# Attention step: division on POOL by head, rotary products from PSUM, squares on ScalarE, key norm after the rotation

## What was changed

The inverse row sums are computed in two parts, three heads early and the last head after its exponential, and POOL multiplies the probabilities head by head instead of VectorE. The copy of the projections out of PSUM is gone except for the new value rows; the cosine and sine products of the queries and the key are made by VectorE straight from PSUM, and POOL adds them in one pass of 640 elements. ScalarE squares each head with an accumulated sum, where one pass of squares and a reduction on VectorE did so before. The norm of the key is applied by ScalarE to the rotated key. The list of events and the order of VectorE's output split follow.

```diff
@@ -637,13 +637,13 @@
         raw = [sb(f"raw{p}", [128, WC]) for p in two]
-        qkv = sb("qkv", [128, WP])
+        vn = [sb(f"vn{p}", [128, D]) for p in two]
         sq = sb("sq", [128, (G + 1) * D])
...
         rms = [sb(f"rms{p}", [128, G + 1]) for p in two]
-        q_cos, q_sin, q_rot = (sb(n, [128, G * D]) for n in ("q_cos", "q_sin", "q_rot"))
-        k_cos, k_sin, k_rot = (sb(n, [128, D]) for n in ("k_cos", "k_sin", "k_rot"))
+        qk_cos, qk_sin, qk_rot = (sb(n, [128, (G + 1) * D]) for n in ("qk_cos", "qk_sin", "qk_rot"))
+        k_rot = sb("k_rot", [128, D])
         qt_hi, qt_lo = (sb(n, [128, G * S], F32R) for n in ("qt_hi", "qt_lo"))
@@ -695,9 +695,8 @@
                 if st.has(0, STEPS) and st.has(2, STEPS):
+                    sp.wait_ge(ev["q_parts"], st.past())
                     sp.wait_ge(ev["k_parts"], st.past())
-                    sp.wait_ge(ev["q_sin_out"], st.past())
-                    sp.wait_ge(ev["q_cos_out"], st.past())
                     st.hold()
@@ -723,7 +722,7 @@
-                    pe.wait_ge(ev["k_sum"], st.past())
+                    pe.wait_ge(ev["k_rot_out"], st.past())
                     pe.wait_ge(ev["q_lo"], st.past())
@@ -789,6 +788,7 @@
                             pe.wait_ge(ev["sq_out"], st.past(1))
+                            pe.wait_ge(ev["k_parts"], st.past(1))
                         else:
@@ -828,10 +828,10 @@
                 if st.has(1, STEPS):
-                    pe.wait_ge(ev["q_sum"], st.past(1))
+                    pe.wait_ge(ev["qk_sum"], st.past(1))
                     pe.wait_ge(ev["pt_lo_out3"], st.past(-1))
                     for h in heads:
-                        last = nc.tensor.transpose(ring[1][:, h * S:(h + 1) * S], q_rot[:, h * D:(h + 1) * D], ident[:, :])
+                        last = nc.tensor.transpose(ring[1][:, h * S:(h + 1) * S], qk_rot[:, h * D:(h + 1) * D], ident[:, :])
                     last.then_inc(ev["q_put"], 1)
@@ -880,22 +880,36 @@
                 if st.has(1, STEPS):
                     act.wait_ge(ev["proj"], st.past(1))
-                    act.wait_ge(ev["q_cos_out"], st.past())
-                    act.wait_ge(ev["q_sin_out"], st.past())
-                    act.wait_ge(ev["k_parts"], st.past())
-                    act.wait_ge(ev["v_out"], st.past())
-                    nc.scalar.copy(qkv[:, :], slot[i0][:, 0:WP]).then_inc(ev["qkv_out"], 1)
-                    act.wait_ge(ev["ss_out"], st.past())
-                    nc.scalar.activation(sq[:, :], slot[i0][:, 0:(G + 1) * D], ACT.Square).then_inc(ev["sq_out"], 1)
+                    act.wait_ge(ev["v_out"], st.past(-1))
+                    nc.scalar.copy(vn[i1][:, :], slot[i0][:, WP - D:WP]).then_inc(ev["vn_out"], 1)
+                    act.wait_ge(ev["ms"], st.past())
+                    nc.scalar.activation(sq[:, G * D:(G + 1) * D], slot[i0][:, G * D:(G + 1) * D], ACT.Square,
+                                         accum_out=ssum[:, G:G + 1]).then_inc(ev["sq_k"], 1)
                 if st.has(-1, STEPS):
                     probs_hi(0)
+                if st.has(1, STEPS):
+                    act.wait_ge(ev["q_parts"], st.past(1))
+                    for h in heads:
+                        last = nc.scalar.activation(sq[:, h * D:(h + 1) * D], slot[i0][:, h * D:(h + 1) * D], ACT.Square,
+                                                    accum_out=ssum[:, h:h + 1])
+                    last.then_inc(ev["sq_out"], 1)
+                def key_scale():
+                    act.wait_ge(ev["qk_sum"], st.past(1))
+                    act.wait_ge(ev["rms_out"], st.past(1))
+                    act.wait_ge(ev["kn_put"], st.past())
+                    nc.scalar.activation(k_rot[:, :], qk_rot[:, G * D:(G + 1) * D], ACT.Copy,
+                                         scale=rms[i1][:, G:G + 1]).then_inc(ev["k_rot_out"], 1)
...
                         act.wait_ge(ev["pt_put4"], st.past(-2))
-                        act.wait_ge(ev["rs"], st.past(-2))
+                        act.wait_ge(ev["rs_late"], st.past(-2))
                     nc.scalar.activation(prob[i0][:, h, :], score[h % 2][:, :], ACT.Exp, bias=nbias[:, h:h + 1],
@@ -905,6 +919,8 @@
                         exps(kt - 2)
+                    if st.has(1, STEPS) and kt == 2:
+                        key_scale()
                 if st.has(1, STEPS):
@@ -923,23 +939,17 @@
-                    pool.wait_ge(ev["qkv_out"], st.past(1))
-                    pool.wait_ge(s_rope[st.parity(1)], st.loads(1))
-                    nc.gpsimd.tensor_tensor(q_cos[:, :].rearrange("p (h d) -> p h d", h=G),
-                                            qkv[:, 0:G * D].rearrange("p (h d) -> p h d", h=G),
-                                            rope[i1][:, 0:D].unsqueeze(1).to_broadcast([128, G, D]),
-                                            ALU.mult).then_inc(ev["q_cos_out"], 1)
-                    pool.wait_ge(ev["ss_out"], st.past(1))
+                    pool.wait_ge(ev["k_parts"], st.past(1))
+                    pool.wait_ge(ev["q_put"], st.past())
+                    pool.wait_ge(ev["k_rot_out"], st.past())
+                    nc.gpsimd.tensor_tensor(qk_rot[:, :], qk_cos[:, :], qk_sin[:, :], ALU.add).then_inc(ev["qk_sum"], 1)
+                    pool.wait_ge(ev["sq_out"], st.past(1))
                     pool.wait_ge(ev["exp3"], st.past(-1))
...
                     nc.gpsimd.tensor_tensor(rms[i1][:, :], rms[i1][:, :], half_neg[:, :], ALU.pow).then_inc(ev["rms_out"], 1)
-                    pool.wait_ge(ev["q_sin_out"], st.past(1))
-                    pool.wait_ge(ev["q_put"], st.past())
-                    nc.gpsimd.tensor_tensor(q_rot[:, :], q_cos[:, :], q_sin[:, :], ALU.add).then_inc(ev["q_sum"], 1)
                 if st.has(0, CHUNKS - AHEAD):
@@ -947,17 +957,30 @@
                     pool.sem_inc(ev["w_lo_out"], 1)
+                if st.has(0, STEPS):
+                    for h in heads:
+                        if h == 0:
+                            pool.wait_ge(ev["rs_early"], st.past())
+                            st.hold()
+                        if h == G - 1:
+                            pool.wait_ge(ev["rs_late"], st.past())
+                            st.hold()
+                        last = nc.gpsimd.tensor_scalar(prob[i0][:, h, :], prob[i0][:, h, :], rsum[:, h:h + 1], 1.0,
+                                                       ALU.mult, ALU.mult)
+                    last.then_inc(ev["norm"], 1)
                 if st.has(1, STEPS):
...
                     pool.wait_ge(ev["pv4"], st.past(-1))
+                    pool.wait_ge(ev["vn_out"], st.past(1))
                     st.hold()
                     nc.gpsimd.tensor_copy(v_hi[i1][:, 0:CT, :], kv[i1][:, :, D:2 * D])
-                    nc.gpsimd.tensor_copy(v_hi[i1][:, CT, :], qkv[:, WP - D:WP]).then_inc(ev["v_hi_out"], 1)
+                    nc.gpsimd.tensor_copy(v_hi[i1][:, CT, :], vn[i1][:, :]).then_inc(ev["v_hi_out"], 1)
                     pool.wait_ge(ev["v_hi_out"], st.past(1))
...
                                             v_hi[i1][:, 0:CT, :].bitcast(F32), ALU.subtract)
-                    nc.gpsimd.tensor_tensor(v_lo[i1][:, CT, :], qkv[:, WP - D:WP],
+                    nc.gpsimd.tensor_tensor(v_lo[i1][:, CT, :], vn[i1][:, :],
                                             v_hi[i1][:, CT, :].bitcast(F32), ALU.subtract).then_inc(ev["v_out"], 1)
@@ -978,41 +1001,42 @@
-                ending = not st.has(1, STEPS)
-                if st.has(-2, STEPS) and ending:
+                if st.has(-1, STEPS):
+                    dve.wait_ge(ev["exp3"], st.past(-1))
+                    nc.vector.reciprocal(rsum[:, G - 1:G], psum_row[i1][:, G - 1:G]).then_inc(ev["rs_late"], 1)
+                if st.has(-2, STEPS):
                     output_lo()
-                if st.has(-1, STEPS):
-                    dve.wait_ge(ev["exp3"], st.past(-1))
-                    nc.vector.reciprocal(rsum[:, :], psum_row[i1][:, :]).then_inc(ev["rs"], 1)
-                    dve.wait_ge(ev["rs"], st.past(-1))
-                    for h in heads:
-                        last = nc.vector.tensor_scalar(prob[i1][:, h, :], prob[i1][:, h, :], rsum[:, h:h + 1], None, ALU.mult)
-                    last.then_inc(ev["norm"], 1)
                 if st.has(0, STEPS):
...
                     nc.vector.tensor_tensor(kt_lo[:, 0:L], ring[0][:, :], kt_hi[:, 0:L].bitcast(F32), ALU.subtract).then_inc(ev["kc_lo"], 1)
-                if st.has(-2, STEPS) and not ending:
-                    output_lo()
-                if st.has(0, STEPS):
                     dve.wait_ge(ev["kn_hi"], st.past())
...
+                    half = D // 2
                     dve.wait_ge(s_rope[st.parity(1)], st.loads(1))
-                    dve.wait_ge(ev["qkv_out"], st.past(1))
-                    dve.wait_ge(ev["q_sum"], st.past())
-                    qs = q_sin[:, :].rearrange("p (h d) -> p h d", h=G)
```

(62 more changed lines are left out.)

## The computation

```python
def _L1_cond_ref(x, Wq, Wk, Wv, Wo, q_norm_w, k_norm_w, k_cache, v_cache, block_table, cache_seqlens):
    D, HQ, HK = (128, 32, 8)
    ...
    q = jnp.einsum('bsd,ed->bse', x, Wq).reshape(bsz, seqlen, HQ, D)
    k = jnp.einsum('bsd,ed->bse', x, Wk).reshape(bsz, seqlen, HK, D)
    v = jnp.einsum('bsd,ed->bse', x, Wv).reshape(bsz, seqlen, HK, D)
    q = _rmsnorm(q, q_norm_w)
    k = _rmsnorm(k, k_norm_w)
    pos = cache_seqlens[:, None] + jnp.arange(seqlen)[None, :]
    q = _rope(q, pos)
    k = _rope(k, pos)
    ...
    k_all = jnp.concatenate([kc, k], axis=1)
    v_all = jnp.concatenate([vc, v], axis=1)
    ...
    scores = jnp.einsum('bqhd,bkhd->bhqk', q, k_all) * SCALE
    scores = jnp.where(valid[:, None, None, :], scores, -1e+30)
    probs = jax.nn.softmax(scores, axis=-1)
    o = jnp.einsum('bhqk,bkhd->bqhd', probs, v_all)
    o = o.reshape(bsz, seqlen, HQ * D)
    return jnp.einsum('bse,de->bsd', o, Wo)

x = x + _L0_ffn_ref(_L0_cond_ref(x, ...), ...)
x = x + _L1_ffn_ref(_L1_cond_ref(x, ...), ...)
```

## Where the time went without the edit

| | |
|---|---|
| time, median of 3 runs | 1382.06 us (1380.61 to 1387.44) |
| span of the profiled execution | 1373.2 us |
| PE busy | 1268.1 us, 92% of the span |
| DVE busy | 1205.4 us, 88% |
| ACT busy | 718.9 us, 52% |
| POOL busy | 629.1 us, 46% |
| two steps of attention, 36.00 us from 636 us on | PE 34.67, DVE 33.64, ACT 20.55, POOL 17.10 us; granted clock 1.00 |

### One profiled run, no edit

The page is one execution under the profiler, slowest core; times in us unless marked ns, Lnnn a source line. Parts: engine busy times, 40 slices in busy tenths (PEclk is TensorE's granted clock), DMA queues, the critical chain, the costliest instruction groups (busy, mean ns, idle before and its releaser), DMA issues. The chain is left out here.

```text
span 1373.2 us, 31676 instructions
## 1 busy us (share of the span) xinstructions
PE 1268.1 (92%) x7192; PEld 1059.4 (77%) x7192; DVE 1205.4 (88%) x2426; ACT 718.9 (52%) x1378; POOL 629.1 (46%) x643
## 2 busy tenths in 40 slices
PE   5986899999999999999999999999999999999876
PEld 2755788888888888888888888888888888888654
DVE  5656899999999999999999999999999999999656
ACT  3223555555555555655555555555555655555442
POOL 3354454444444544444455444445444444454036
PEclk9997999999999999999999999999999999999999
DMA  6784333333333333333233333332333333332012
GB/s 241 279 296 136 100 108 111 111 110 113 114 97 92 111 110 111 110 115 109 94 99 110 110 110 113 115 97 92 110 111 111 110 115 110 93 98 68 1 31 93
DMA packets 97722, 156.57 MB, mean 114 GB/s; under 512 B 21913, under 2 KB 54810, under 8 KB 96674
## 3 DMA queue, kind: packets, MB, share of 16 engines
q1 hardware_dynamic: 97698, 156.30, 35.6%
HBM read 145.71 MB, written 10.51 MB: 114 GB/s over the span
## 5 line engine op out<-in xcount | busy, mean ns | idle before, releaser
L860 ACT CAST pt_hi<-ring 128x512 fp32r<-128x512 f32 x320 | 186.9, 585 | 315.0 <-PE ring L770 315.0
L899 ACT ACTIVATE prob<-score,nbias,rms 128x640 f32<-128x640 f32 x256 | 236.3, 923 | 86.1 <-DVE nbias L1038 79.7
L974 DVE TENSOR_TENSOR pt_lo<-ring,pt_hi 128x512 fp32r<-128x512 f32 x320 | 217.9, 681 | 14.1 <-ACT pt_hi L860 8.3
L770 PE MATMUL ring<-ident,prob 128*128 128x128 f32 x1280 | 192.9, 274 | 27.4 <-DVE kt_lo L994 27.4
L955 POOL CAST v_hi<-kv 128x512 fp32r<-128x512 f32 x64 | 39.2, 613 | 381.0 <-issue 381.0
L770 PEld LDWEIGHTS ring<-ident,prob 128*128 128x128 f32 x1280 | 154.1, 140 | 73.1 <-issue 35.1
L1034 DVE CUSTOM_DVE_ANT_0 score<-slot,mask 128x640 f32<-128x640 f32 x256 | 207.9, 812 | 0.3 <-PE slot L800 0.3
L990 DVE TENSOR_SCALAR prob<-prob,rsum 128x640 f32<-128x640 f32 x256 | 201.0, 846 | 2.3
L154 PE MATMUL slot<-w_hi,x1ts 128*128 (+1 forms) x512 | 179.1, 350 | 3.0 <-PEq L182 3.0
L156 PE MATMUL slot<-w_hi,x1ts 128*128 (+1 forms) x512 | 173.1, 338 | 0.0
L155 PE MATMUL slot<-w_lo,x1ts 128*128 (+1 forms) x512 | 173.0, 338 | 0.0
(11 more groups left out here) (157 smaller groups left out, 2768.4 us busy)
## 6 DMA issues: line engine op xcount, KB each, us to landing
kv<-in_kv SPq DMA_DIRECT2D x1024, 32.0 KB, 1.6
x1ts<-x1t_scratch SPq DMA_DIRECT2D x64, 512.0 KB, 3.4
mask<-mask_scratch SPq DMA_DIRECT2D x64, 320.0 KB, 3.8
raw<-in_weights SPq DMA_DIRECT2D x63, 320.0 KB, 3.9
rope<-rope_scratch SPq DMA_DIRECT2D x64, 256.0 KB, 3.8
wc<-in_adapter_w SPq DMA_DIRECT2D x8, 1024.0 KB, 5.5
x1t_scratch<-x1t SPq DMA_DIRECT2D x8, 512.0 KB, 4.8
raw_a<-in_weights SPq DMA_DIRECT2D x9, 320.0 KB, 5.9
```

Source lines behind the costliest of these rows:

```text
L770: last = nc.tensor.transpose(bank[:, h * S:(h + 1) * S], prob[i1][:, h, kt * 128:(kt + 1) * 128], ident[:, :])
L860: nc.scalar.copy(pt_hi[u][:, :], ring[kt % 2][:, :]).then_inc(ev[f"pt_hi_out{kt}"], 1)
L899: nc.scalar.activation(prob[i0][:, h, :], score[h % 2][:, :], ACT.Exp, bias=nbias[:, h:h + 1], scale=rms[i0][:, h:h + 1], accum_out=psum_r ...
L974: nc.vector.tensor_tensor(pt_lo[u][:, :], ring[kt % 2][:, :], pt_hi[u][:, :].bitcast(F32), ALU.subtract).then_inc(ev[f"pt_lo_out{kt}"], 1)
```

## A guess before measuring

TensorE was taken to set the pace, busy 34.67 of 36.00 us; two gaps of 1.03 us a step make 66 us, of which 57 were expected to go, giving 1325 us, between 1308 and 1365.

## Timing with the edit

The edit saved 6.2% of the run time.

The kernel after takes 1295.23 us (median, 1289.41 to 1301.86); the kernel before, timed beside it, takes 1382.83 us. The ratio on record is 0.9381, with a 95% interval from 0.9352 to 0.9411; the two medians by themselves give 0.9366.

What follows compares the result with a forecast made beforehand.

Steps and rivals of the forecast that it cites:

- the two gaps: End of the projections: TensorE's weight loads wait on VectorE's splits behind the division, 1.03 us of a step, 66 over 64.
- the first gap: Ahead of the first transposes: weight loads stand still 0.63 us until the low part of the cached keys is there.
- second gap: Ahead of the output projection: weight loads stand still 0.40 us until the low part of the output is there.
- POOL in time: Division on POOL: about 770 ns a head, 3.1 us for four, ending near 653.4, ahead of the transposes at 654.8.
- The slower end of the forecast: POOL's division at 1575 ns a pass: each step 0.9 us longer, time about 1438 us; chance of slower 0.10.
- none of them holds TensorE now: VectorE's reduction of squares, combined key products and projections copy go too, but were said not to hold TensorE.
- allowance: Taken off the gain for waits that return elsewhere: 57 us expected of the 66.
- ScalarE's idle half: What replaces the reduction, key products and copy on ScalarE was said to fit into its idle half; no time given.

## Afterwards

### Why the prediction was right in direction and too small

**The cause.** The kernel after is faster because TensorE no longer waits for VectorE at three places, and no new wait took their place. A step fell from 18.33 to 17.01 us, and 1.26 of these 1.32 us are idle time of TensorE's weight loads there: ahead of the transposes of the probabilities (1.16 to 0.55 us), ahead of the output projection (0.60 to 0.13) and ahead of the transposes of the cached keys (0.32 to 0.14). In the profile TensorE is busy for 850.0 of 850 us, where it was 818.8.

**Both halves of the change are needed.** The division alone moved to POOL gave 1372.3 us; all the other parts without it gave 1352.3; together they give 1295.2. That is 11.5, 31.5 and 87.6 us of gain, each against the kernel before timed beside it, so half of the gain belongs to neither half alone. With the division moved alone, the two gaps at the end of the projections did go, but TensorE then waited 0.85 us of a step for a low part of the probabilities, behind query products, the reduction of the squares and key products in VectorE's queue. In the kernel before, that low part had been 0.16 us ahead of its use. Taking just the 0.81 us of the reduction out of that queue as well brought 1323.3 us; putting the key's norm behind the rotation instead brought 1326.9.

**The two gaps** that the prediction read off before the transposes and the output projection, 1.03 us of a step or 66 us, were real: they fell by 0.61 and 0.47 us. The division stood for 3.19 us in VectorE's queue ahead of the subtractions that make the low parts of the cached keys and of the output, on which TensorE waited. With the division put back there in the otherwise new kernel, the idle time at the two places rose again from 0.55 to 0.93 and from 0.13 to 0.60 us, and the kernel took 1352.3 us, 57.0 more. So 0.85 us of the fall belong to the division; the other 0.23, all at the first gap, belong to the other parts. One reading was loose: the prediction put the whole second gap down to the low part of the output, but in its step TensorE's weight load started 0.34 us after that part had ended, where the transposes followed theirs by 0.12. What held it for the difference is not shown.

**POOL in time.** The prediction had POOL finish the division before the transposes want it, and that was right. A pass over 640 elements with a scalar per row was estimated at 770 ns and took 804; in the step looked at, the last head ended 1.4 us ahead of the transposes. That is the near line rate for one input that the Trainium skill gives for POOL (GPSIMD Engine Reference, Engine selection), and this trace agrees: 1.26 ns an element, against 2.44 for the two-input pass of the same size (1559 ns). VectorE's own pass over the same tile had taken 855 ns before. The slower end of the forecast, a pass of 1575 ns, did not come.

**The step that failed** is the sentence that the reduction of the squares, the key products and the copy of the projections go too "but none of them holds TensorE now". It put the parts other than the division at nothing, and they are worth 31.5 us by themselves, close to the 30 us by which the measured 1295 us lies below the forecast of 1325. Two things were wrong with it. The key products, in a queue that was already late, did hold TensorE: they stand between the maxima and push back what follows, up to the last low part of the probabilities, and the transposes of the cached keys, which follow it, stood 0.32 us of a step, where 0.14 remains after. Moving the key products out of that place, in the kernel with the division on POOL, took this gap from 0.45 to 0.14 us, though the reduction was still there. And what does not hold TensorE now may hold it as soon as the first holder is gone, which is what the run with the division alone showed. With the other parts at nothing, the division alone should have come to the forecast's 1325 us, or to 1316 with no allowance (1382 less 66); it came to 1372.

**The allowance.** The prediction took 9 us off the 66 for waits that return elsewhere. In the whole change none returned. With the division alone one did, and it took back most of the 66. That moving the division was worth 57.0 us in the otherwise new kernel, just the 57 of the forecast, is luck: it rests on 0.85 us of a step and no returning wait, not on 1.03 us less an allowance.

**The sum.** The three places give 1.26 us of a step, 81 us over 64 steps: 39 at the transposes of the probabilities, 30 at the output projection and 12 at the transposes of the cached keys. The 0.06 us of a step outside them make 4 us more. The last 3 of the measured 88 us are not put down to a place.

**ScalarE** took 540.3 us in 850, against 481.5, and TensorE is busy throughout: the prediction's word that the squares by head and the scale of the key fit in ScalarE's idle half held.

### What to carry to other kernels

When one engine's queue makes another wait at one place, look on along the same queue: the next results in it may be on time only because the waiting engine is late. Taking out the first item can then move the wait to the next one, and the gain comes only when the queue from there on is short enough too; here 0.81 us of a step made the difference of 49 us. Where a step runs round in a loop, do the sum for the whole queue between two meetings of the engines, not for the item at which the profile shows the gap.

### What the runs showed of the hardware

VectorE operations with both inputs in SBUF stood while POOL ran a pass with two inputs. Before, the key's cosine product of 128 columns, with the norm in it, took 1204 ns on the mean, beside POOL's weight pass; after, the plain product read from PSUM took 282 ns. The place of the input alone does not make the difference: where the plain product kept both inputs in SBUF but came while POOL stood idle (at 641.18, POOL's pass having ended at 640.24), it took 276 ns on the mean. The query's sine products of 256 columns went from 959 to 414 ns with one input in PSUM. With the division alone moved, two products of 64 columns took 1.78 us from 649.13 on, and ended 0.27 us after POOL's pass (649.02 to 650.64). The Trainium skill says that VectorE with two SBUF inputs contends with a POOL instruction that reads SBUF, and that the later one blocks (SBUF — State Buffer, Who interferes with whom); the trace agrees. By itself this was not the cause of the wait that the moved division left: with the products still blocked, the reduction's removal took it away.

With the division moved, the query products read from PSUM and the reduction put later, the kernel took 1506 us, and the granted clock of TensorE sank to 0.55, near the lower of its two levels (1.2 of 2.4 GHz), in the 2 us from 666 on, after a pause of 2.15 us in its weight loads that ended at 665.30; it was 1.00 in the 2 us ahead. With the division alone moved, where the pauses were 0.85 us, it stayed at 1.00. Against that run the wait is 1.26 us of a step longer (2.11 and 0.85 us) and the step 2.13 us longer (20.33 and 18.20), so more was lost than the wait itself; how much of that is the clock was not measured apart.
